# Second-layer experts: the weights' low parts on VectorE, their high parts on ScalarE, GpSimd left with gathers and adds

## The diff under test

The low parts move from GpSimd to VectorE, and the high parts from VectorE to ScalarE, behind its squares. GpSimd no longer touches the weights.

```diff
             @block.gpsimd
-                def low_parts(e, n):
-                    pool.wait_ge(high_done, FIRST + e)
-                    pool.nop(nofuse=True)
-                    pool.tensor_tensor(w1[n][1][:, :, :], raw1[:, :, :], w1[n][0][:, :, :].bitcast(F32), ALU.subtract)
-                    pool.tensor_tensor(w2[n][1][:, :, :], raw2[:, :, :], w2[n][0][:, :, :].bitcast(F32), ALU.subtract).then_inc(low_done, 1)
...
                     one_block(begin)
-                    if not last:
-                        low_parts(e + 1, 1 - n)
                     for_rest(pool, begin, e, one_block)
             @block.scalar
+                def high_parts(e, n):
+                    act.activation(w1[n][0][:, :, :], raw1[:, :, :], ACT.Copy)
+                    act.activation(w2[n][0][:, :, :], raw2[:, :, :], ACT.Copy).then_inc(high_done, 1)
...
                         squares(e + 1)
+                        high_parts(e + 1, 1 - n)
                         roots(e + 1, 1 - n)
             @block.vector
-                def high_parts(e, n):
-                    dve.wait_ge(raw_in, e * 32)
-                    dve.tensor_copy(w1[n][0][:, :, :], raw1[:, :, :])
-                    dve.tensor_copy(w2[n][0][:, :, :], raw2[:, :, :]).then_inc(high_done, 1)
+                def low_parts(e, n):
+                    dve.wait_ge(high_done, FIRST + e)
+                    dve.tensor_tensor(w1[n][1][:, :, :], raw1[:, :, :], w1[n][0][:, :, :].bitcast(F32), ALU.subtract)
+                    dve.tensor_tensor(w2[n][1][:, :, :], raw2[:, :, :], w2[n][0][:, :, :].bitcast(F32), ALU.subtract).then_inc(low_done, 1)
...
                     one_block(e, begin, n)
                     if not last:
-                        high_parts(e + 1, 1 - n)
+                        low_parts(e + 1, 1 - n)
                         scales(e + 1, 1 - n)
```

## The computation

```python
def _wn(v, g):
    n = jnp.sqrt(jnp.sum(v * v, axis=-1, keepdims=True))
    return v / jnp.maximum(n, EPS) * g[:, None]
...
for i in range(E):
    mask = jnp.any(top_idx == i, axis=1).astype(xf.dtype)[:, None]
    xm = xf * mask
    W1 = _wn(w1_v[i], w1_g[i])
    h = xm @ W1.T + b1[i]
    h = h * jax.nn.sigmoid(h)
    W2 = _wn(w2_v[i], w2_g[i])
    out = out + mask * (h @ W2.T + b2[i])
```

## The kernel as it stood

| what | us |
|---|---|
| time, median of 3 runs (3666.67 to 3674.67) | 3670.18 |
| the profiled execution's own time | 3678.91 |
| its span | 3677.2 |
| TensorE busy | 3026.3 (82%) |
| VectorE busy | 2416.0 (66%) |
| ScalarE busy | 1327.0 (36%) |
| GpSimd busy | 871.3 (24%) |

### One profiled run, no edit

The page is one execution under the profiler, slowest core; times in us unless marked ns, Lnnn a source line. Parts: engine busy times, 40 slices in busy tenths (PEclk is TensorE's granted clock), DMA queues, the critical chain, the costliest instruction groups (busy, mean ns, idle before and its releaser), DMA issues. The chain is left out here.

```text
span 3677.2 us, 45117 instructions
## 1 busy us (share of the span) xinstructions
PE 3026.3 (82%) x14970; PEld 1727.0 (47%) x14971; DVE 2416.0 (66%) x3826; ACT 1327.0 (36%) x1575; POOL 871.3 (24%) x530
## 2 busy tenths in 40 slices
PE   7814888845998997699889899897899999999986
PEld 4502677745998996122223223221444444444443
DVE  4567677535666665667667677683677777776773
ACT  2200121121444442055545455455244444443331
POOL 1200566503445442110110110100211121121210
PEclk9955899956999998599999999999899999999998
DMA  3100333351222222423313303300100111011011
GB/s 119 69 30 6 75 88 88 49 195 41 64 58 61 71 34 54 74 29 59 59 14 59 69 5 60 56 8 23 39 30 10 44 44 44 10 56 55 6 44 58
DMA packets 121862, 189.35 MB, mean 51 GB/s; under 512 B 35453, under 2 KB 85650, under 8 KB 115280
## 3 DMA queue, kind: packets, MB, share of 16 engines
q1 hardware_dynamic: 94960, 152.80, 16.1%
q0 software_dynamic: 26752, 34.64, 5.8%
HBM read 124.65 MB, written 61.08 MB: 51 GB/s over the span
## 5 line engine op out<-in xcount | busy, mean ns | idle before, releaser
L2015 DVE TENSOR_REDUCE main_neg_max_half<-main_test 128x1 f32<-128x512 f32 x1024 | 652.2, 685 | 236.1 <-PE main_test L1838 222.4
L1945 ACT ACTIVATE main_probs<-main_score 128x1024 f32<-128x1024 f32 x512 | 501.2, 1022 | 436.1 <-PE main_score L1853 435.6
L1838 PE MATMUL main_test<-main_k_stack,main_q_stack 96*128 96x512 bf16 x1024 | 386.4, 409 | 114.1 <-DVE main_neg_max_half L2015 72.0
L2544 ACT ACTIVATE packed_probs<-packed_score 128x1024 f32<-128x1024 f32 x256 | 262.4, 1025 | 400.2 <-PE packed_score L2424 397.1
L2663 DVE TENSOR_REDUCE packed_neg_max_half<-packed_test 128x1 f32<-128x512 f32 x512 | 333.2, 685 | 96.9 <-PE packed_test L2405 92.8
L1838 PEld LDWEIGHTS main_test<-main_k_stack,main_q_stack 96*128 96x128 bf16 x1024 | 85.9, 98 | 520.6 <-DVE main_neg_max_half L2015 464.6
L1853 PE MATMUL main_score<-main_q_stack,main_k_stack 98*128 98x512 bf16 x1024 | 312.6, 389 | 19.8 <-ACT main_mod L1929 6.0
L1865 PE MATMUL main_acc<-main_probs,main_v 128*32 128x512 f32 x2048 | 278.6, 614 | 6.4 <-DVE main_context L2007 4.3
L2436 PE MATMUL packed_acc<-packed_probs,packed_v 128*64 128x512 f32 x1024 | 266.1, 628 | 0.0
L2405 PE MATMUL packed_test<-packed_k_a,packed_q_a 128*128 128x512 f32 x512 | 209.9, 452 | 56.6 <-DVE packed_neg_max_half L2663 45.9
L2608 POOL TENSOR_TENSOR packed_q_a<-packed_raw_q,packed_q_a 64x1024 fp32r<-64x1024 f32 x32 | 76.4, 2388 | 666.6 <-DVE packed_k_a L2660 619.8
(11 more groups left out here) (398 smaller groups left out, 6504.9 us busy)
## 6 DMA issues: line engine op xcount, KB each, us to landing
keep_ffn_w_raw<-in_l_w SPq DMA_DIRECT2D x16, 1024.0 KB, 5.9
keep_ffn_w_raw<-in_l_w SPq DMA_DIRECT2D x24, 512.0 KB, 4.5
main_q_stack<-scratch_q_parts SPq DMA_DIRECT2D x48, 256.0 KB, 9.8
main_k_stack<-scratch_k_parts SPq DMA_DIRECT2D x48, 256.0 KB, 19.3
packed_rden<-scratch_rden SPq DMA_DIRECT2D x32, 256.0 KB, 3.5
scratch_q_parts<-main_parts SPq DMA_DIRECT2D x8, 768.0 KB, 4.0
scratch_k_parts<-main_parts SPq DMA_DIRECT2D x8, 768.0 KB, 6.1
scratch_xn<-linattn_xn SPq DMA_DIRECT2D x4, 1024.0 KB, 6.6
```

Of the source, the lines that this page charges most:

```text
L1838: pe.matmul(take_test()[:, :], q_stack[0:STACK, h, t * P:(t + 1) * P], k_stack[0:STACK, h, chunk_at(chunk)], start=True, stop=True).then_i ...
L1945: act.activation(probs[t % 2][j][:, :], take_unit()[:, :], ACT.Exp).then_inc(unit_used, 1)
L2015: dve.tensor_reduce(neg_max_half[:, x // QC, x % QC:x % QC + 1], take_test()[:, :], AX.X, ALU.max, negate=True).then_inc(test_used, 1)
L2544: act.activation(probs[h % 2][t % RING][:, :], take_unit()[:, :], ACT.Exp).then_inc(unit_used, 1)
```

## Measured

Run time went down by 1.1%.

| | before | after |
|---|---|---|
| median, us | 3670.05 (3666.67 to 3674.67, 4 runs) | 3628.17 (3624.48 to 3641.34, 4 runs) |
| span of the profiled execution, us | 3677.2 | 3622.7 |
| TensorE's waits for VectorE's splits in the stage, us | 31.2 in 6 places | none |

The ratio after to before is 0.9892, with a 95% interval of 0.9863 to 0.992: the change made the kernel 1.1% faster, 41.9 us by the medians.

The account below looks back on a forecast made before the run. The prediction took TensorE's down products, waiting at expert switches for VectorE's splits, as the bound: 31.2 us of gaps plus 11 us of half clock, 42 us in all, gave 3629 us, range 3619 to 3650.

Parts of the forecast that it names:

- TensorE's 31.2 us of waits for VectorE's splits: At changes of expert, six waits of TensorE's down products for VectorE's splits, 31.2 us in all, would close.
- TensorE's clock, granted at half behind each of the six gaps: Products in the 4 us behind each gap run at half rate; removing this saves 1.9 us a gap, 11 us.
- the sum is 42 us: Total saving claimed in the stage: 31.2 us of closed gaps plus 11 us of half clock.
- two subtractions on VectorE take 2.3 us each and ScalarE's copies 1.9 us each: At a switch, copies run 1100.8 to 1104.6 and subtractions 1104.6 to 1109.2, ahead of the norms at 1111.54.
- the first split would be ready before TensorE asks for it: At the shown switch, scales end some 6 us earlier; first split done near 1116, TensorE asks at 1116.8.
- late loads could turn the change into a loss: At seven switches, late copies delay VectorE's scales and splits: 15 us more, 3685 us; chance of slower 0.02.

## Afterwards

### Why the prediction was right

The main cause of the outcome, 3628.17 us after 3670.05 us, is that GpSimd's subtraction of the weights' low parts no longer holds VectorE. Before, VectorE's two small operations on the norms took 6.36 us at a switch of experts, and ended as GpSimd's subtraction ended; after, 0.37 us. TensorE's down products wait for the splits of their block into high and low parts, which VectorE makes behind those operations. With two subtractions of the same size put back on GpSimd, on tiles that nobody waits for, the kernel took 3694.98 us beside 3678.23 us for the kernel before on the same chip; with one it took 3660.7 us.

The kernel before also shows the other case. There are seven switches, but only six waits. At the first switch GpSimd's subtractions end at 916.13, ahead of the norms, and VectorE's two operations take 0.37 us:

```profile
911.07 5.06 POOL L1320 TENSOR_TENSOR ffn_w_low<-keep_ffn_w_raw,ffn_w_high 128x2048 fp32r<-128x2048 f32 x1
...
917.02 0.37 DVE L1461 TENSOR_SCALAR keep_norm_w<-keep_norm_w 128x8 f32<-128x8 f32 x2 [12.13 <-ACT ffn_bias L1376]
```

Point by point:

- That TensorE's 31.2 us of waits for VectorE's splits would go: they went. TensorE's idle time in the stage fell from 35.0 to 3.9 us.
- That TensorE's clock, granted at half behind each of the six gaps, costs 1.9 us a gap, 11 us in all: this term was too small. It was read off one switch, where products ran at a clock of 0.50 for some 3.8 us. At the other five, products ran at that clock for 3.4 to 5.8 us, 28 us over all six by a count of single microseconds, half of which is 14 us. TensorE's busy time in the stage fell by 16.2 us, so some 2 us of that are not accounted for by the gaps.
- That the sum is 42 us: the stage became 47.3 us shorter in the two profiles, 31.1 us of idle and 16.2 us of busy time, and the medians differ by 41.9 us, with an interval of the ratio that spans 29 to 50 us. That the predicted 3629 us and the median of 3628.17 us lie within 1 us of each other is luck: one term of the sum was 3 to 5 us too small, and neither time is known that closely.
- That two subtractions on VectorE take 2.3 us each and ScalarE's copies 1.9 us each: 2.29, 2.28 and 1.90 us. Both fit ahead of ScalarE's roots of the norms, with 2.63 us left at the switch in question.
- That the first split would be ready before TensorE asks for it: it was, but the margin at that switch is only some 0.2 us (1096.39 against a product that starts at 1096.57), where the forecast had 0.8 us.
- That late loads could turn the change into a loss: at the first switch VectorE did wait 4.95 us for ScalarE's copies, but still had 4.79 us to wait for the roots, so nothing was lost.

The change makes two moves, the low parts from GpSimd to VectorE and the high parts from VectorE to ScalarE, and the first carries it. With ScalarE's copies alone added to the kernel before, the ratio was 0.9988 (0.9977 to 0.9999). With GpSimd relieved and both parts left on VectorE, it was 0.9877 (0.9857 to 0.9897), as good as the whole change.

On holding, the Trainium skill says in "SBUF — State Buffer", section "Who interferes with whom", that VectorE and GpSimd share a pair of ports, that whichever of two instructions that need it issues first has it for the whole instruction, and that the other one blocks fully; it lists tensor_scalar among VectorE's operations that can need the pair. The traces agree on the blocking: two operations that take 0.37 us together lasted until 0.2 us behind GpSimd's end. They differ on how long it lasts: where GpSimd ran two subtractions back to back, VectorE mostly did not get its turn between them (at one switch with two put back, it was held from 989.22 to 997.38, GpSimd's second having started at 992.12), and the measurement decides. It is not always so: with two put back behind a drain, at the last switch VectorE's operations ended at 1323.95, 0.2 us behind the first of the two subtractions (1323.72). No run here shows the ports themselves.

### What to carry to other kernels

An engine with time to spare can still be the wrong place for elementwise work: GpSimd was 24% busy, and its 10 us of subtractions cost TensorE 5 us of idle time and 2 to 3 us of half clock at six switches. Where a tiny VectorE instruction shows microseconds of busy time, look for a GpSimd operation that ends at the same moment. A run that puts the suspected work back on tiles nobody waits for tells holding from waiting for data, but it has to land at the same place in time: one drain ahead of it moved most of the loss to late gathers at nearly the same total (3689.45 us, and 3694.98 us without the drain).

### What the runs showed of the hardware

Not every gap was followed by half clock. In the run with one subtraction put back on GpSimd, TensorE's wait of 4.65 us, to 989.99, was followed by products at half clock, and a wait of 1.08 us, to 1109.15, was not (engines by stretch of that run; the clock is the third number from the end):

```profile
986.00:990.00 4.00, 0.01 (x1) 0.01 (x1) 3.06 (x6) 0.00 (x0) 0.00 (x0) 0.73 0.24 71
990.00:994.00 4.00, 4.00 (x18) 4.00 (x19) 3.70 (x8) 0.68 (x1) 0.00 (x0) 0.50 0.02 4
1108.00:1110.00 2.00, 0.92 (x8) 0.85 (x8) 1.85 (x4) 0.69 (x2) 0.00 (x0) 1.00 0.00 0
```

The clock fell within the long gap, from 2.4 to 1.2 GHz, and 18 products ran in the 4 us behind it. Of the four other waits of that run, those of 2.78 and 2.90 us were followed by half clock, those of 1.11 and 1.27 us were not.

VectorE's subtractions lengthen GpSimd's work too. While VectorE makes the low parts in the kernel after, GpSimd's add at that place takes longer than its neighbour a block earlier (timeline of GpSimd):

```profile
1073.38 1.68 POOL L1331 DMA_INDIRECT scratch_x<-ffn_result,ffn_add_token  x1 [1.70 <-DVE ffn_result L1493]
...
1084.98 3.22 POOL L1331 DMA_INDIRECT scratch_x<-ffn_result,ffn_add_token  x1 [1.77 <-DVE ffn_result L1493]
```

At six of the seven switches one add took 3.2 to 3.3 us; in the kernel before the longest took 1.83 us. Over all 72 adds the mean rose from 1.68 to 1.84 us. No wait of TensorE in the stage ends on an add, so this costs nothing here. In the run with two subtractions put back on GpSimd, VectorE's own subtraction for a low part was held at the first switch as well, 11.03 us instead of 2.29.
